# Self-attention of a three-stage transformer layer: z normalised by ScalarE behind exponential 1, with a shift per row made by GpSimd, instead of by VectorE

**Trace summary.** How to read it: one execution, slowest core, us unless ns; L and a number is a source line. 1 busy time by engine, 2 the same in 40 slices (tenths; PEclk the granted TensorE clock), 3 DMA queues, 4 the chain that set the end, 5 groups by cost and what they waited for, 6 DMA issues and landing times. The chain is left out here.

```text
span 3223.8 us, 86267 instructions
## 1 busy us (share of the span) xinstructions
PE 3021.7 (94%) x32716; PEld 2155.4 (67%) x32716; DVE 2418.9 (75%) x4948; ACT 2027.1 (63%) x3700; POOL 1537.5 (48%) x1845
## 2 busy tenths in 40 slices
PE   7999999999999699999996499999999999999995
PEld 4666666666666488888885366666666666666664
DVE  5999999999998588888885466666666666666653
ACT  6888888888887366666663045555455555455553
POOL 6777777777776466666663022222222222222211
PEclk9999999999999799999998599999999999999996
DMA  2111111111110122221211200000000000000000
GB/s 84 36 40 35 35 35 35 35 35 35 36 40 18 40 62 62 62 61 60 60 60 42 79 18 25 31 31 31 31 31 31 31 31 31 30 26 25 16 16 27
DMA packets 91900, 124.99 MB, mean 39 GB/s; under 512 B 31938, under 2 KB 41826, under 8 KB 91106
## 3 DMA queue, kind: packets, MB, share of 16 engines
q1 hardware_dynamic: 91490, 119.49, 11.5%
HBM read 69.12 MB, written 50.33 MB: 37 GB/s over the span
## 5 line engine op out<-in xcount | busy, mean ns | idle before, releaser
L628 ACT ACTIVATE a_e<-a_scores_ps,pre_mul_score 128x1024 f32<-128x1024 f32 x512 | 574.9, 1123 | 142.8 <-PE a_scores_ps L431 142.7
L816 DVE TENSOR_TENSOR a_p<-a_e,a_spread_ps 128x1024 uint8<-128x1024 f32 x512 | 598.0, 1211 | 84.7 <-PE a_spread_ps L458 84.7
L894 POOL TENSOR_TENSOR a_folded<-a_e 128x512 f32<-128x512 f32 x384 | 480.4, 1272 | 77.9 <-DVE a_z L804 53.7
L1853 ACT ACTIVATE ff_gate<-ff_g_ps,ff_bias_g 128x512 f32<-128x512 f32 x256 | 175.6, 686 | 430.0 <-PE ff_g_ps L242 427.7
L1912 DVE SCALAR_TENSOR_TENSOR ff_u<-ff_a_ps,ff_bias_a,ff_gate 128x512 f32<-128x512 f32 x256 | 191.3, 747 | 333.7 <-PE ff_a_ps L242 238.9
L1193 ACT ACTIVATE a_e<-a_scores_ps,pre_mul_score 128x512 f32<-128x512 f32 x320 | 215.2, 693 | 165.8 <-PE a_scores_ps L1106 165.7
L242 PE MATMUL ff_out_ps<-ff_w_hi,ff_u_hi 128*128 128x256 f16 x1024 | 280.0, 273 | 0.0
L242 PE MATMUL ff_out_ps<-ff_w_hi,ff_u_lo 128*128 128x256 f16 x1024 | 279.9, 273 | 0.0
L242 PE MATMUL ff_out_ps<-ff_w_lo,ff_u_hi 128*128 128x256 f16 x1024 | 279.9, 273 | 0.0
L2154 POOL TENSOR_TENSOR ff_rstd<-ff_var_eps,l_half_power 128x4 f32<-128x4 f32 x32 | 32.3, 1009 | 442.6 <-DVE ff_var_eps L1898 442.6
L1309 DVE TENSOR_TENSOR a_p<-a_e,a_spread_ps 128x512 uint8<-128x512 f32 x320 | 214.1, 687 | 23.7 <-PE a_spread_ps L1127 23.5
(11 more groups left out here) (312 smaller groups left out, 8519.8 us busy)
## 6 DMA issues: line engine op xcount, KB each, us to landing
a_xs<-x_dram SPq DMA_DIRECT2D x64, 256.0 KB, 2.8
x<-a_y SPq DMA_DIRECT2D x64, 256.0 KB, 2.7
a_x_ring<-x SPq DMA_DIRECT2D x64, 256.0 KB, 2.6
x<-a_x_ring SPq DMA_DIRECT2D x64, 256.0 KB, 2.8
ff_x<-x SPq DMA_DIRECT2D x32, 512.0 KB, 3.7
out_dram<-ff_z_wide SPq DMA_DIRECT2D x32, 512.0 KB, 2.8
a_ctx<-ctx_turned_dram SPq DMA_DIRECT2D x64, 77.0 KB, 2.6
ff_ctx<-ctx_dram SPq DMA_DIRECT2D x32, 154.0 KB
```

Source lines behind the costliest of these rows:

```text
L628: nc.scalar.activation(e[:, j % 2, u], scores_ps, ACT.Exp, scale=score_mul[:, 0:1]).then_inc(s["exp_out"], 1)
L816: nc.vector.tensor_tensor(p_bytes[u], e[:, j % 2, u], spread_ps[u % 2][:].unsqueeze(2).to_broadcast([P, HU, TT, N]), ALU.mult).then_inc(s[ ...
L894: nc.gpsimd.tensor_tensor(folded[:, u], e[:, j % 2, u, :, 0], e[:, j % 2, u, :, 1], ALU.add).then_inc(s["fold_out"], 1)
L1853: nc.scalar.activation(gate[:, f % 2], g_ps[f % 2][:], ACT.Gelu, bias=bias_g[:, f:f + 1], scale=1.0 / (SZ * SW)).then_inc(s["gate_out"], 1)
```

**Starting point.**

| what | value |
| --- | --- |
| time, median of 3 | 3220.89 us (3220.38 to 3225.62) |
| profiled execution | 3225.61 us, span 3223.8 us |
| busy in the span | PE 94%, DVE 75%, ACT 63%, POOL 48% |
| 400 to 1000 us (all self-attention), busy of 600.00 | PE 584.20, DVE 544.75, ACT 520.53, POOL 459.70; granted clock 1.00 |
| the same stretch, idle ahead of the exponentials L628 | 79.8 us, all for PE scores |
| the same stretch, idle ahead of the quantising L816 | 44.5 us, all for PE spread |
| the same stretch, GpSimd's wait for DVE z ahead of L894 | 32.5 us, 38 times |

**Reference program.**

```python
h1 = _ln(x, ln1_g, ln1_b)                       # (x - mean) * rsqrt(var + 1e-5) * g + b
q, k, v = h1 @ wq, h1 @ wk, h1 @ wv             # split into 16 heads
sim = einsum('bhid,bhjd->bhij', _fq(q, dq, 128.0, 8), _fq(k, dk, 128.0, 8)) * SCALE
attn = softmax(sim, axis=-1)
out = einsum('bhij,bhjd->bhid', _fq(attn, dw, 0.0, 8), _fq(v, dv, 128.0, 8))
x = out.reshape(b, n, D) @ wo + bo + x
...
```

**Patch.** VectorE no longer writes z = (x - mean) * rstd. After the statistics it makes a negated mean, GpSimd makes rstd and then shift = -mean * rstd, and ScalarE writes z = rstd * x + shift in two activations per sequence, after exponential 1 and the second widening of v and ahead of exponential 2. GpSimd no longer waits for z of the same step. rstd has two buffers instead of one.

```diff
--- before.py
+++ after.py
@@ -315,7 +315,9 @@
         moments = sc.sb("moments", [P, TT, 6])
         mean_var = sc.sb("mean_var", [P, 2, TT, 2])
         var_eps = sc.sb("var_eps", [P, TT])
-        rstd = sc.sb("rstd", [P, TT])
+        rstd = sc.sb("rstd", [P, 2, TT])
+        neg_mean = sc.sb("neg_mean", [P, 2, TT])
+        shift = sc.sb("shift", [P, 2, TT])
         z = sc.sb("z", [P, 2, TT, D])
         zt_hi, zt_lo = (sc.sb(n, [P, KT, N], F16) for n in ("zt_hi", "zt_lo"))
         q8, k8 = (sc.sb(n, [P, KT, N], I8) for n in ("q8", "k8"))
@@ -356,7 +358,7 @@
         s = {n: sc.sem(n) for n in (
             "ident_in", "vectors_in", "raw_in1", "raw_in2", "consts_in", "consts_in2", "setup", "setup_pool", "setup_pool2", "bias_spread", "shares_done",
             "share2_done", "scaled_out", "w_hi_out", "w_lo_out", "scaled2_out", "w_hi2_out", "w_lo2_out", "factors_out", "factors2_out", "inverse_out", "gain_out",
-            "inverse2_out", "v_flat_out", "x_in0", "x_in1", "moments_out", "mean_out", "var_out", "rstd_out", "z_out", "xb_out",
+            "inverse2_out", "v_flat_out", "x_in0", "x_in1", "moments_out", "mean_out", "neg_mean_out", "var_out", "rstd_out", "shift_out", "z_out", "xb_out",
             "zt_done", "zt_hi_out", "zt_lo_out", "q_done", "k_done", "v_done", "q8_out", "k8_out", "v8_out",
             "q16_out", "k16_out", "v16_out", "scores_done", "exp_out", "fold_out", "sums_done", "recip_out", "piece_a_out", "rest_a_out",
             "piece_b_out", "r_split_out", "spread_done", "p16_out", "weighted", "o_hi_out", "o_lo_out",
@@ -627,6 +629,15 @@
                     act.wait_ge(s["scores_done"], UNITS * t + u + 1)
                     nc.scalar.activation(e[:, j % 2, u], scores_ps, ACT.Exp, scale=score_mul[:, 0:1]).then_inc(s["exp_out"], 1)
 
+                def normalise(t, j):
+                    slot, par = j % XRING, j % 2
+                    act.wait_ge(s["rstd_out"], t + 1)
+                    act.wait_ge(s["shift_out"], t + 1)
+                    hold(act, s["zt_done"], t - 1)
+                    for tt in range(TT):
+                        ins = nc.scalar.activation(z[:, par, tt], xs[:, slot, tt], ACT.Identity, bias=shift[:, par, tt:tt + 1], scale=rstd[:, par, tt:tt + 1])
+                    ins.then_inc(s["z_out"], 1)
+
                 def high_z(t, j):
                     act.wait_ge(s["zt_done"], t + 1)
                     hold(act, s["v_done"], t)
@@ -676,6 +687,9 @@
                         widen_v(t, j, 0)
                         exp(t, j, 1)
                         widen_v(t, j, 1)
+                    if turned:
+                        normalise(t + 2, j + 2)
+                    if cur:
                         exp(t, j, 2)
                     if prep:
                         round_q(t + 1, j + 1)
@@ -793,16 +807,10 @@
                     for tt in range(TT):
                         nc.vector.bn_aggr(mean_var[:, par, tt], moments[:, tt]).then_inc(s["mean_out"], 1)
                     dve.wait_ge(s["mean_out"], TT * (t + 1))
+                    hold(dve, s["shift_out"], t - 1)
+                    nc.vector.tensor_scalar(neg_mean[:, par], mean_var[:, par, :, 0], -1.0, None, ALU.mult).then_inc(s["neg_mean_out"], 1)
                     hold(dve, s["rstd_out"], t)
                     nc.vector.tensor_scalar(var_eps[:], mean_var[:, par, :, 1], EPS, 1.0 / (SZ * SZ), ALU.add, ALU.mult).then_inc(s["var_out"], 1)
-
-                def normalise(t, j):
-                    slot, par = j % XRING, j % 2
-                    dve.wait_ge(s["rstd_out"], t + 1)
-                    hold(dve, s["zt_done"], t - 1)
-                    for tt in range(TT):
-                        ins = nc.vector.tensor_scalar(z[:, par, tt], xs[:, slot, tt], mean_var[:, par, tt, 0:1], rstd[:, tt:tt + 1], ALU.subtract, ALU.mult)
-                    ins.then_inc(s["z_out"], 1)
 
                 def reciprocals(t, j):
 
@@ -844,8 +852,6 @@
                     turned, prep, quant, done = real(t + 2), real(t + 1), real(t - 1), real(t - 2)
                     if real(t - 3):
                         residual(t - 3, j - 3)
-                    if turned:
-                        normalise(t + 2, j + 2)
                     if t == -2:
                         scale_weights()
                     if quant:
@@ -903,10 +909,12 @@
                     turned, prep, cur, quant = real(t + 2), real(t + 1), real(t), real(t - 1)
                     if turned:
                         pool.wait_ge(s["var_out"], t + 3)
-                        hold(pool, s["z_out"], t + 2)
-                        nc.gpsimd.tensor_tensor(rstd[:], var_eps[:], half_power[:], ALU.pow).then_inc(s["rstd_out"], 1)
-
-                        pool.wait_ge(s["z_out"], t + 3)
+                        hold(pool, s["z_out"], t + 1)
+                        par = j % 2
+                        nc.gpsimd.tensor_tensor(rstd[:, par], var_eps[:], half_power[:], ALU.pow).then_inc(s["rstd_out"], 1)
+                        pool.wait_ge(s["rstd_out"], t + 3)
+                        pool.wait_ge(s["neg_mean_out"], t + 3)
+                        nc.gpsimd.tensor_tensor(shift[:, par], neg_mean[:, par], rstd[:, par], ALU.mult).then_inc(s["shift_out"], 1)
                     if cur:
                         fold(t, j, 0)
                     if quant:
```

**Effect.** Run time went up by 1.1%.

The changed kernel takes 3257.08 us (median of 4 runs, 3253.89 to 3262.56) against 3221.43 us for the kernel before beside it. The ratio is 1.011, 95% interval 1.0092 to 1.0127: slower by 30 to 41 us. The profiled executions have spans of 3252.0 and 3223.8 us, 28.2 us apart.

The account below looks back on a forecast made before the run. The loop through ScalarE was to bound self-attention: 16.02 - 0.25 slack + 0.5 for the activations = 16.27 us, +0.25 us in some 62 steps, +15 us; 3235 us, between 3208 and 3255, chance of slower 0.60.

Parts of the forecast that it names:

- the loop through ScalarE: Self-attention: exponentials 2 to 5 move back about 0.5 us, then spread 3 and quantise 3; step 16.27 us, +0.25 us.
- The length of the step before: Self-attention: a step takes 16.02 us, from exponential 0 at 711.57 to the next at 727.59.
- slack on ScalarE's way to quantise 3: From exponential 4 by scores of unit 5 and spread 3 to quantise 3: about 0.25 us of slack.
- The price of the activations: ScalarE, ahead of exponential 2: two activations of 128x256, about 0.8 to 0.9 us a pair, 0.32 us of it idle.
- The strongest way to the other side: Larger ScalarE slack lets the shorter VectorE and GpSimd loop set the step: 0.3 us off, 3202 us; chance of faster 0.22.

**Why the prediction had the direction right and the size too small.**

The names used here: a step handles one sequence and lasts from one exponential 0 to the next. In it TensorE makes the scores of eight units, and ScalarE turns each into an exponential (0 to 7). For the sequence before, TensorE spreads the split reciprocals of the row sums, which come from VectorE and GpSimd (spread 0 to 7), and VectorE quantises with them (quantise 0 to 7). The prediction was 3235 us, 15 us more than the kernel before; measured were 3257.08 against 3221.43 us.

**What the change cost.** The main cause is the place of the two new activations on ScalarE: they stretch the time from exponential 0 to exponential 2 from 3.43 to 3.99 us, and in a step where ScalarE, TensorE and VectorE form one closed loop this goes into the step almost whole: a regular step grows from 15.74 to 16.21 us, by 0.47 us, in some 62 steps. With the two activations added to the kernel before and nothing else changed, their output unused, the kernel took 3254.46 us, ratio 1.0093 (1.0078 to 1.0108). The same activations in ScalarE's idle gaps ahead of exponentials 6 and 0 made 1.0014 (1.0004 to 1.0024).

**That the loop through ScalarE would become the limit: borne out.** The prediction said that exponentials 2 to 5 would move back, that the scores, spread 3 and quantise 3 would follow, and that from quantise 3 to the next exponential 0 there would be 5.98 us that nothing shortens. The changed kernel has these 5.98 us, and its step of 16.21 us was forecast as 16.27. Two things qualify this. The route that it named from exponential 2 to quantise 3, by exponential 4 and spread 3, is one of two that end together in the changed kernel; the other goes by spread 0 and quantise 0, from which VectorE needs 4.00 us without a pause, and the runs don't part them. And that 16.27 lies so close is partly luck, as two errors nearly cancel: in the step that was read, exponential 2 to quantise 3 took 6.62 us against 6.24 us in the changed kernel, so the slack in that step was 0.38 us and not 0.25, while the activations cost 0.56 us and not 0.5.

**The length of the step before: wrong, and this made most of the miss.** This is the step of the prediction that failed. The prediction took 16.02 us for a step, and with it 0.25 us of slack on ScalarE's way to quantise 3, from one step of the timeline. Nearly all steps take 15.72 to 15.77 us; the one that was read is one of four, of some sixty, that are about 0.3 us longer. In it GpSimd waited 0.47 us between two of its own operations instead of 0.17 us, so the spread and VectorE came late and ScalarE's leg seemed to have 0.25 us of slack. In a regular step it has 0.07 us: exponential 2 to quantise 3 is 6.32 us before and 6.24 to 6.25 us in the kernels where ScalarE sets it. So the forecast gain of 0.25 us by slack was 0.18 us too much. Against a regular step of 15.74 us, the forecast's own 16.27 us would have meant 0.53 us more a step, some 33 us, and not 15. A count would have shown it: 305 exponentials, 8 to a step, in the 600 us from 400 to 1000 us are 38.1 steps of 15.7 us.

**The price of the activations: a little too low.** The pair was put at 0.8 to 0.9 us, from activations of 0.50 us with one operand per row. These have two, a scale and a shift, and take 0.59 us each; from the start of the pair to the start of exponential 2 it is 0.99 us. Of this they fill the idle 0.32 us and the 0.10 us by which rows of one engine overlap, so the stretch grew by 0.56 us and not 0.5. The Trainium skill, page "ScalarE: Activation LUTs", section "What ACT_TABLE_LOAD costs", states 186 ns + 0.833 ns per element with immediate scale and bias, some 93 ns more for each pointer operand, and an overlap of about 93 ns back to back. By that, an estimate is 585 ns for one and 0.98 us for the pair's spacing, and this trace agrees: 589 ns mean and 0.99 us.

Together: 0.25 us forecast, 0.18 for the slack and 0.04 to 0.06 for the price make the measured 0.47 us per step. Over 62 steps this is 29 us, and the traces have 27.3 us, since the kernel before has a few long steps more. The two profiled executions differ by 28.2 us; the medians by 35.7 us, with an interval from 30 to 41. The profiled one of the changed kernel was the fastest of its four, that of the kernel before the slowest of its four, and the stages behind self-attention, the same in all kernels, vary from 2176 to 2181 us between traces. Whether the remaining few microseconds are more than such spread is not settled.

**The strongest way to the other side, that the shorter VectorE and GpSimd path would set a shorter step: there was next to nothing to gain.** The prediction put this path at 0.25 to 0.65 us shorter per step. With nobody writing z from the third sequence on, and the small operations kept, the kernel took 3224.19 us, ratio 0.9997 (0.9988 to 1.0006). GpSimd then had its split reciprocals ready 0.40 us earlier after exponential 0, 4.86 instead of 5.26 us, but TensorE began the spread at 5.31 instead of 5.32 us. So the path did become shorter by what was forecast, but in TensorE's fixed order the spread stands behind the projection of k and the scores of unit 3. All that the 62 steps gained was 3.4 us (976.04 against 979.40). VectorE's wait of 1.15 us ahead of quantise 0 looked like a wait for GpSimd's chain and was in fact bound twice, by the chain and by this order, within 0.1 us. Freeing one of the two frees almost nothing.

**The dose agrees.** With one activation in the slot the stretch is 3.50 us and the kernel 3226.36 us (ratio 1.0006, 0.9997 to 1.0016). With the two activations spread over the gaps ahead of exponentials 1 and 2 the stretch is 3.60 us and the kernel 3236.45 us (1.0033, 1.0023 to 1.0044). With both ahead of exponential 2 it is 3.99 us and 3257.08 us. From 3.50 us on, the step is the stretch plus 6.25 plus 5.98 us: 15.73, 15.83 and 16.22 us by this sum, 15.73, 15.84 and 16.21 us in the traces.

**What to carry to other kernels.**

Before reading slack from one step of a software pipeline, list the spacing of an instruction that occurs once per step, over many steps, and read a step that has the usual spacing; here 0.25 us of slack was read from an odd one where a regular step has 0.07 us. When work moves to another engine, compare its duration with the idle time in its very slot, not with the engine's idle time over the step: ScalarE had 2.1 us of idle time per step, but only 0.32 us where the 0.99 us were put. And before counting a wait as gain, see whether the engine that ends it has something else ahead of that instruction in its own order.

**What the runs showed of the hardware.**

An activation of 128x256 f32 from SBUF to SBUF took 399 ns with a constant scale, 499 ns with a scale per row (both Copy) and 589 ns with a scale and a shift per row (Identity), so here each operand per row came with 0.09 to 0.10 us more. GpSimd's product of two 128x2 tiles took 0.20 us, its power on the same shape 0.73 us. VectorE's negation of 128x2 moved the instructions behind it by only 0.07 us. Four of some sixty steps of the kernel before are about 0.3 us longer. In the one that was read GpSimd's chain has a wait of 0.47 instead of 0.17 us, and from 150 to 970 us no other step has this, so the long steps have more than one cause. What causes them was not tested.
